# Causal mask of the second attention's row maxima moved from TensorE into a fused VectorE operation; one projection each for keys and queries

### What is the reference?

```python
qkv = h @ attn_w
q, k, v = jnp.split(qkv, 3, axis=-1)
...
q = q * cos + _rotate_half(q) * sin
k = k * cos + _rotate_half(k) * sin
scores = jnp.einsum('bqhd,bkhd->bhqk', q, k) / jnp.sqrt(jnp.float32(D))
causal = jnp.tril(jnp.ones((T, T), dtype=bool))
scores = jnp.where(causal, scores, jnp.float32(-1e+30))
p = jax.nn.softmax(scores, axis=-1)
y = jnp.einsum('bhqk,bkhd->bqhd', p, v).reshape(B, T, C)
return y @ proj_w
```

### What was edited?

In `row_max` the mask matmul is gone. VectorE takes the maximum of each head with one `tensor_tensor_reduce`, which negates the scores, adds the causal mask from SBUF, writes the sums back to the same PSUM columns and accumulates their minimum: one operation per head. Keys and queries are projected once each; VectorE multiplies the projection by cosine, and each half of the partitions by sine into the other half. The sine table is rolled by 64 rows for that. The orders of the steps are new on all engines (not shown in full; the steps themselves are the same otherwise).

```diff
-    x_loaded=16, xn_ready=4, xh_ready=4, xhT_psum=1, h_ready=1, conv_ready=1, qk_psum=4, rope_read=4,
+    x_loaded=16, xn_ready=4, xh_ready=4, xhT_psum=1, h_ready=1, conv_ready=1, qk_psum=2, rope_read=6,
...
+            def masked_min(t, at, dst):
+
+                return v.tensor_tensor_reduce(out=at, in0=at, in1=causal_b[:, T - P * (t + 1):T], scale=-1.0,
+                                              scalar=3e38, op0=ALU.add, op1=ALU.min, accum_out=dst)
+
...
-                    v.tensor_tensor(rope[:, k, :], ps[:, 4, :], (cosT, sinT)[k], ALU.mult).then_inc(rope_read, 1)
-                    if k:
-                        dve.wait_ge(rope_read, count(nn, EARLY["rope_read"], 2 * z + 2))
-                        link_e(v.tensor_tensor(rope[:, 0, :], rope[:, 0, :], rope[:, 1, :], ALU.add))
+                    low, high = slice(0, P // 2), slice(P // 2, P)
+                    v.tensor_tensor(rope[:, 0, :], ps[:, 4, :], cosT, ALU.mult).then_inc(rope_read, 1)
+                    v.tensor_tensor(rope[low, 1, :], ps[high, 4, :], sinT[high, :], ALU.mult).then_inc(rope_read, 1)
+                    v.tensor_tensor(rope[high, 1, :], ps[low, 4, :], sinT[low, :], ALU.mult).then_inc(rope_read, 1)
+                    dve.wait_ge(rope_read, count(nn, EARLY["rope_read"], 3 * z + 3))
+                    link_e(v.tensor_tensor(rope[:, 0, :], rope[:, 0, :], rope[:, 1, :], ALU.add))
...
-                    src = ps[:, 5 + u % 2, 0:k * wd].rearrange("p (k w) -> p k w", w=wd)
-                    v.tensor_reduce(nmx[:, h:h + k, t], src, AX.X, ALU.max, negate=True).then_inc(bmax_ready, 1)
+                    for n in range(k):
+                        ins = masked_min(t, ps[:, 5 + u % 2, n * wd:(n + 1) * wd], nmx[:, h + n, t:t + 1])
+                    ins.then_inc(bmax_ready, 1)
...
-                    mm(ps[:, 4, :], wrot[:, 2 * z + k, :, :].rearrange("c d h -> c (d h)"), hc[:, :],
+                    mm(ps[:, 4, :], wqk[:, z, :, :].rearrange("c d h -> c (d h)"), hc[:, :],
                        start=True, stop=True).then_inc(qk_psum, 1)
...
-                        mm(ps[:, b, o:o + wd], qst[0:SHIFT_ROW, h, tile(t)], kst[0:SHIFT_ROW, h, 0:wd],
-                           start=True, stop=False)
-                        ins = mm(ps[:, b, o + t * P:o + wd], ident_b[:, :], up_b[:, :], start=False, stop=True)
+                        ins = mm(ps[:, b, o:o + wd], qst[0:SHIFT_ROW, h, tile(t)], kst[0:SHIFT_ROW, h, 0:wd],
+                                 start=True, stop=True)
                     ins.then_inc(bs_psum, 1)
```

More of the change, by code:

```diff
@@ L75, in shape_constants @@
     k[:, K_COS:K_COS + T] = np.repeat(np.cos(ang), HEADS, 0)
-    k[:, K_SIN:K_SIN + T] = np.repeat(np.sin(ang) * sign, HEADS, 0)
+    k[:, K_SIN:K_SIN + T] = np.roll(np.repeat(np.sin(ang) * sign, HEADS, 0), P // 2, 0)
     before = np.arange(EXPERTS)[None, :] < np.arange(EXPERTS)[:, None]
@@ L148 @@
[L148 to L177, removed]
@@ L178 @@
-        ("exps", 36), ("exps", 37), ("exps", 38), ("turn_x",), ("transpose_hq", 2), ("attend", 3, 0), ("exps",
-        39), ("exps", 40), ("transpose_hq", 3), ("exps", 41), ("attend", 3, 1), ("exps", 42), ("exps", 43),
-        ("down1",), ("attend", 3, 2), ("attend", 3, 3),
+        ("kq", 0), ("divide", 0), ("v", 0), ("divide", 1), ("kq", 1), ("divide", 2), ("scores", 0, 0),
+        ("scores", 0, 1), ("divide", 3), ("scores", 0, 2), ("join",), ("scores", 0, 3), ("project_y",),
+        ("project_v",), ("kq", 2), ("scores", 1, 0), ("v", 1), ("scores", 1, 1), ("z", 0), ("scores", 1, 2),
@@ new lines @@
+        ("transpose3",), ("scores", 1, 3), ("route",), ("v", 2), ("kq", 3), ("rank",), ("scores", 2, 0),
+        ("scores", 2, 1), ("z", 1), ("scores", 2, 2), ("scores", 2, 3), ("v", 3), ("kq", 4), ("transpose2",),
+        ("keys1",), ("row_max", 0), ("row_max", 1), ("queries1",), ("row_max", 2), ("values1",), ("row_max",
+        3), ("scores", 3, 0), ("row_max", 4), ("scores1", 0), ("row_max", 5), ("row_max", 6), ("scores1", 1),
+        ("row_max", 7), ("row_max", 8), ("scores1", 2), ("row_max", 9), ("row_max", 10), ("scores1", 3),
@@ new lines @@
+        ("row_max", 11), ("row_max", 12), ("scores1", 4), ("scores", 3, 1), ("scores1", 5), ("row_max", 13),
+        ("scores1", 6), ("scores1", 7), ("z", 2), ("scores", 3, 2), ("row_max", 14), ("v", 4), ("row_max",
+        15), ("scores", 3, 3), ("row_max", 16), ("row_max", 17), ("kq", 5), ("row_max", 18), ("row_max", 19),
+        ("row_max", 20), ("scores", 4, 0), ("row_max", 21), ("row_max", 22), ("scores", 4, 1), ("scores", 4,
+        2), ("z", 3), ("scores", 4, 3), ("row_max", 23), ("row_max", 24), ("kq", 6), ("v", 5), ("scores", 5,
@@ new lines @@
+        0), ("row_max", 25), ("row_max", 26), ("scores", 5, 1), ("row_max", 27), ("probs_T1", 0, 0),
+        ("scores", 5, 2), ("probs_T1", 0, 1), ("row_max", 28), ("row_max", 29), ("z", 4), ("scores", 5, 3),
+        ("probs_T1", 0, 2), ("row_max", 30), ("row_max", 31), ("kq", 7), ("probs_T1", 0, 3), ("v", 6),
+        ("scores", 6, 0), ("row_max", 32), ("row_max", 33), ("mix1", 0), ("scores", 6, 1), ("row_max", 34),
+        ("probs_T1", 1, 0), ("scores", 6, 2), ("row_max", 35), ("probs_T1", 1, 1), ("z", 5), ("scores", 6, 3),
@@ new lines @@
+        ("row_max", 36), ("probs_T1", 1, 2), ("v", 7), ("row_max", 37), ("scores", 7, 0), ("probs_T1", 1, 3),
+        ("row_max", 38), ("row_max", 39), ("scores", 7, 1), ("scores", 7, 2), ("mix1", 1), ("scores", 7, 3),
+        ("row_max", 40), ("row_max", 41), ("z", 6), ("row_max", 42), ("row_max", 43), ("sort",), ("z", 7),
+        ("project1",), ("shift_rows",), ("ao",), ("gate", 0), ("exps", 0), ("exps", 1), ("value", 0), ("exps",
+        2), ("gate", 1), ("exps", 3), ("transpose_xq",), ("value", 1), ("turn", 0), ("exps", 4), ("gate1", 0),
@@ new lines @@
+        ("exps", 5), ("transpose1",), ("down", 0), ("exps", 6), ("gate", 2), ("exps", 7), ("attend", 0, 0),
+        ("attend", 0, 1), ("exps", 8), ("exps", 9), ("value", 2), ("exps", 10), ("exps", 11), ("turn", 1),
+        ("attend", 0, 2), ("attend", 0, 3), ("exps", 12), ("up1", 0), ("down", 1), ("exps", 13), ("project",
+        0), ("gate", 3), ("gate1", 1), ("exps", 14), ("value", 3), ("turn", 2), ("up1", 1), ("exps", 15),
+        ("exps", 16), ("down", 2), ("exps", 17), ("exps", 18), ("attend", 1, 0), ("exps", 19), ("exps", 20),
@@ new lines @@
+        ("attend", 1, 1), ("exps", 21), ("exps", 22), ("gate", 4), ("attend", 1, 2), ("attend", 1, 3),
+        ("value", 4), ("turn", 3), ("exps", 23), ("transpose_hq", 0), ("exps", 24), ("down", 3), ("gate", 5),
+        ("exps", 25), ("value", 5), ("turn", 4), ("project", 1), ("gate1", 2), ("exps", 26), ("exps", 27),
+        ("down", 4), ("up1", 2), ("exps", 28), ("gate", 6), ("exps", 29), ("value", 6), ("transpose_hq", 1),
+        ("exps", 30), ("exps", 31), ("attend", 2, 0), ("attend", 2, 1), ("turn", 5), ("exps", 32), ("exps",
@@ L181 @@
+        33), ("gate1", 3), ("down", 5), ("turn", 6), ("up1", 3), ("attend", 2, 2), ("attend", 2, 3), ("exps",
+        34), ("down", 6), ("transpose_hq", 2), ("exps", 35), ("exps", 36), ("turn_x",), ("exps", 37), ("exps",
+        38), ("exps", 39), ("attend", 3, 0), ("exps", 40), ("exps", 41), ("transpose_hq", 3), ("exps", 42),
+        ("exps", 43), ("attend", 3, 1), ("attend", 3, 2), ("down1",), ("attend", 3, 3),
     ],
@@ L183 @@
         ("divide", 0), ("divide", 1), ("divide", 2), ("scores", 0, 0), ("scores", 0, 1), ("divide", 3),
[L184 to L192, removed]
@@ L208 @@
-        ("up1", 3), ("round_h", 3, 0), ("round_h", 3, 1), ("round_h", 3, 2), ("down1",),
+        ("take_over",), ("scores", 0, 2), ("scores", 0, 3), ("project_y",), ("begin",), ("ln3_stats",),
+        ("norm", 0), ("ln3_root",), ("scores", 1, 0), ("scores", 1, 1), ("ln3_apply",), ("ln2_stats",),
+        ("scores", 1, 2), ("scores", 1, 3), ("route",), ("norm", 1), ("place",), ("scores", 2, 0), ("scores",
+        2, 1), ("ln2_root",), ("scores", 2, 2), ("scores", 2, 3), ("ln2_apply",), ("norm", 2), ("row_max", 0),
@@ new lines @@
+        ("row_max", 1), ("row_max", 2), ("values1",), ("row_max", 3), ("row_max", 4), ("row_max", 5),
+        ("row_max", 6), ("row_max", 7), ("row_max", 8), ("row_max", 9), ("row_max", 10), ("row_max", 11),
+        ("scores", 3, 0), ("scores", 3, 1), ("row_max", 12), ("row_max", 13), ("block_max1", 0),
+        ("block_max1", 1), ("running_max1",), ("scores", 3, 2), ("row_max", 14), ("shift1", 3), ("sum1", 0),
+        ("sum1", 1), ("sum1", 2), ("row_max", 15), ("sum1", 3), ("row_max", 16), ("scores", 3, 3), ("row_max",
@@ new lines @@
+        17), ("row_max", 18), ("row_max", 19), ("row_max", 20), ("scores", 4, 0), ("norm", 3), ("ratios1",),
+        ("scores", 4, 1), ("scores", 4, 2), ("row_max", 21), ("row_max", 22), ("scores", 4, 3), ("row_max",
+        23), ("row_max", 24), ("norm", 4), ("scores", 5, 0), ("row_max", 25), ("row_max", 26), ("row_max",
```

(80 more changed lines are left out.)

30 lines of the change are left out of this document (removed), and 17 rows, old and new, of the table act.

### What did one profiled run look like?

One profiled execution on the slowest core, in us unless ns is written; L12 is line 12 of the kernel. 1 busy time (PEld: TensorE's weight loads), 2 busy tenths in 40 slices (PEclk: granted clock), 3 DMA queues, 4 the chain that ended last, 5 costly groups with the idle time before them and its releaser, 6 DMA issues.

```text
span 3561.9 us, 53255 instructions
## 1 busy us (share of the span) xinstructions
PE 3055.1 (86%) x19535; PEld 1694.9 (48%) x19535; DVE 2179.6 (61%) x4810; ACT 1777.2 (50%) x4252; POOL 858.2 (24%) x1140
## 2 busy tenths in 40 slices
PE   2689799898989989898988989898898989898764
PEld 1245455454545545454554545454554645454432
DVE  5554665756666675667667666766667576654442
ACT  0255555465545546555555655555554555555421
POOL 0010222313222131322223132312213231221323
PEclk7699999999999999999999999999999999999965
DMA  4130302021020302002030300103030120200000
GB/s 105 20 45 1 53 2 44 13 31 26 8 49 2 45 13 37 19 11 46 2 46 11 42 15 18 39 2 55 2 44 12 21 36 2 52 2 12 9 12 3
DMA packets 112900, 89.39 MB, mean 25 GB/s; under 512 B 11202, under 2 KB 107268, under 8 KB 112644
## 3 DMA queue, kind: packets, MB, share of 16 engines
q1 hardware_dynamic: 93956, 70.25, 12.6%
q0 software_dynamic: 4096, 8.40, 0.9%
q10 hardware_dynamic: 14592, 7.34, 0.7%
HBM read 27.05 MB, written 16.19 MB: 12 GB/s over the span
## 4 chain that ended last, share of the span: by engine, by line
PE 67%; DVE 16%; ACT 6%; POOL 4%; issue 3%; DMA 2%; SPq 2%; ACTq 0%; POOLq 0%; DVEq 0%
PE ps L1584 8%; PE ps L1601 7%; PE ps L1742 5%; PE ps L1721 4%; PE ps L1822 4%; DVE nma L1210 4%; PE ps L1561 3%; PE ps L1656 3%; PE ps L1574 3%; PE ps L1645 3%; PE ps L1632 3%; PE ps L1623 3%; PE ps L1702 3%; PE ps L1587 2%; DVE dm L1396 2%
## 5 line engine op out<-in xcount | busy, mean ns | idle before, releaser
L877 ACT ACTIVATE share_a<-ps,nma 128x128 f32<-128x128 f32 (+3 forms) x1024 | 530.7, 525 | 493.8 <-DVE nma L1210 457.8
L1210 DVE TENSOR_REDUCE nma<-ps 128x2 f32<-128x256 f32 (+3 forms) x512 | 420.3, 824 | 376.1 <-PE ps L1587 374.0
L945 ACT ACTIVATE share_z<-ps 128x512 f32<-128x512 f32 (+1 forms) x704 | 372.4, 559 | 355.6 <-PE ps L1723 223.0
L1275 DVE TENSOR_REDUCE nmx<-ps 128x1 f32<-128x384 f32 (+3 forms) x704 | 426.6, 634 | 182.5 <-PE ps L1704 180.6
L722 POOL TENSOR_TENSOR vn<-va,rla 128x512 f32<-128x512 f32 x128 | 133.5, 1043 | 1395.9 <-DVE rla L1181 1395.9
L1702 PE MATMUL ps<-kst,qst 96*128 96x128 bf16 (+3 forms) x1024 | 275.3, 319 | 116.0 <-DVE nmx L1275 77.5
L1601 PE MATMUL ps<-share_a,vn 128*64 128x512 f32 (+3 forms) x2048 | 318.2, 454 | 23.5 <-POOL vn L722 22.4
L1721 PE MATMUL ps<-qst,kst 99*128 99x512 bf16 (+3 forms) x1024 | 257.7, 305 | 41.7 <-DMA qst<-share_h 23.7
L798 POOL TENSOR_TENSOR share_s<-share_s 128x352 f32<-128x352 f32 (+1 forms) x80 | 80.4, 1006 | 830.1 <-DVE share_s L1084 830.1
L1584 PE MATMUL ps<-kq_odd 64*128 64x128 f32 (+3 forms) x1024 | 215.2, 497 | 50.0 <-ACT share_a L877 48.1
L1561 PE MATMUL ps<-xnTd,wkqT 128*128 128x512 f32 x512 | 251.0, 613 | 0.0
(11 more groups left out here) (250 smaller groups left out, 5812.2 us busy)
## 6 DMA issues: line engine op xcount, KB each, us to landing
qst<-part SPq DMA_DIRECT2D x144, 128.0 KB
kst<-part SPq DMA_DIRECT2D x144, 128.0 KB
share_r<-h_sorted SPq DMA_DIRECT2D x16, 448.0 KB, 3.5
y_sorted<-share_a ACTq DMA_DIRECT2D x16, 448.0 KB, 3.0
xin<-in_L_attn_x SPq DMA_DIRECT2D x16, 256.0 KB, 3.9
xk<-xn SPq DMA_DIRECT2D x16, 256.0 KB, 16.1
xres<-in_L_attn_x SPq DMA_DIRECT2D x16, 256.0 KB, 13.5
out<-xn SPq DMA_DIRECT2D x16, 256.0 KB, 17.1
```

The costliest lines, as they stand in the source:

```text
L877: activation(pa[:, h % 4, OFF[t]:OFF[t] + P * (t + 1)], ps[:, b + k, 0:P * (t + 1)], ACT.Exp, bias=nma[:, h, t:t + 1], accum_out=la[:, h, ...
L945: activation(pt[:, n % 2, h % 4:h % 4 + k, 0:wd], src, ACT.Exp, scale=SCALE_B)\
L1210: v.tensor_reduce(nma[:, 2 * p:2 * p + 2, t], ps[:, b:b + 2, 0:P * (t + 1)], AX.X, ALU.max, negate=True).then_inc(amax, 1)
L1275: v.tensor_reduce(nmx[:, h:h + k, t], src, AX.X, ALU.max, negate=True).then_inc(bmax_ready, 1)
```

### What were the times without the change?

| | before |
|---|---|
| median of 3 runs | 3572.19 us |
| span of the profiled execution | 3561.9 us |
| TensorE matmul busy | 3055.1 us (86%) |
| VectorE busy | 2179.6 us (61%) |
| ScalarE busy | 1777.2 us (50%) |
| GpSimd busy | 858.2 us (24%) |
| TensorE's share of the chain that ended last | 67% |
| VectorE reductions of `row_max`, 704 | 426.6 us, mean 634 ns on the page |
| mask matmuls of `row_max`, 1024 | 206.6 us, mean 229 ns on the page |

### Did it help?

Run time went down by 3.7%.

| | before | after |
|---|---|---|
| median | 3572.93 us (4 runs, 3565.97 to 3579.13) | 3434.59 us (4 runs, 3430.55 to 3459.17) |
| ratio of the times | | 0.9631, 95% interval 0.9593 to 0.967 |
| span of the profiled execution | 3561.9 us | 3428.7 us |
| TensorE matmul busy | 3055.1 us | 2961.3 us |
| rest of the span on TensorE | 506.8 us | 467.4 us |

The account below looks back on a forecast made before the run. TensorE was taken to set the pace, with VectorE keeping up. About 90 us off TensorE (60 masks, 30 projections), less a fifth, nothing for the orders: 3572 - 72 = 3500 us, range 3430 to 3585.

Parts of the forecast that it names:

- the side named likeliest: Whole kernel: faster was given 0.80, within 0.2% 0.06, slower 0.14.
- the 72 forecast: Whole kernel: TensorE loses about 90 us of work, a fifth of that gain is lost waiting for banks, so 72 us.
- the orders, counted at nothing: New step orders on all engines: the prediction counted no gain for them.
- the mask, counted at 60 us: Row maxima on TensorE: removing 1024 mask matmuls at about 0.06 us of queue each saves 60 us.
- but for a fifth: TensorE's waits for score banks in the row maxima, with longer VectorE units, take back a fifth of its gain.
- The term of 30 us: Second projection of keys and queries on TensorE: dropping 32 products at 0.94 us each saves 30 us.
- VectorE's bill: Row maxima on VectorE: one operation per head costs 502 us against 427 us, 75 us more.
- nearly 100 us: VectorE's total rise: 75 us for row maxima plus 22 us for three rotation products instead of two.
- The feared half rate: Row maxima on VectorE: fused operation at half rate costs some 800 us, kernel about 3640 us; slower overall had 0.14.

### Why was the prediction right in its range and wrong in its reasons?

The forecast was 3500 us, in a range of 3430 to 3585; 3434.59 us lies in it, near its lower end, and faster was the side named likeliest. The gain was 138 us, about twice the 72 forecast, and the sum behind those 72 does not hold. That the range held is in part luck: the orders, counted at nothing, brought more than the mask, counted at 60 us, failed to bring.

**The main cause of the 138 us is the new order of the steps.** With the operations of before and the new orders alone the kernel took 3474.28 us against 3566.66, 92 us less (ratio 0.9737, 0.9707 to 0.9766). With the new operations in the old orders it took 3579.26 us, 12.6 us more (1.0033, 1.0017 to 1.0049). The prediction said "count nothing for the new orders"; that is the step that failed. On top of the new orders, one projection each for keys and queries brought 42 us more (3474.28 to 3432.57 us), and taking the mask off TensorE nothing (3432.57 to 3434.59).

**The mask: 60 us of TensorE's queue were counted, and they are worth nothing.** With the mask matmuls and the plain reduction put back into the changed kernel the time was 3432.57 us, against 3434.59 with the fused operation. The spacing of 0.059 us per matmul was read rightly from the timeline. The error was the next step, that queue time saved on the busiest engine comes off the end but for a fifth. With the masks gone TensorE's busy time fell by only 30.6 us and the rest of its span rose by 29.5. For the rest of the span there are rows: the waits for the row maxima and for the third attention's copies went from 12.6 to 22.5 and from 26.1 to 39.4 us. For the busy time there is the clock: its mean in the two profiles was 0.927 without the masks and 0.937 with them, and the values matmuls of 512 columns took 676 ns on average instead of 644.
**The projections: 30 us were counted, the runs give up to 42 to 48.** With two projections the kernel is 48 us slower with the fused mask (3482.32 against 3434.59 us) and 42 us slower with the mask on TensorE (3474.28 against 3432.57). In both, the two projections stood side by side, and TensorE waited 26.9 us between them; the old order kept that wait at 4.2 us. The term of 30 us may therefore be of the right size, and part of the rest belongs to the place; two projections set apart in the new orders were not tried.

**VectorE's bill was nearly right.** The forecast was 75 us more for the row maxima. The fused operation put in for the plain reduction raised VectorE's busy time from 2146.3 to 2208.5 us, 62 us. A unit of four heads takes 0.99 us of VectorE and not the 1.16 of four two-operand operations end to end, since the next operation starts while the accumulator is read. For both new operations the forecast was nearly 100 us; in the old orders they raised VectorE's busy time by 95 us (2179.6 to 2274.6). In the changed kernel it rose by only 28.9 us, because in the new orders two other operations, a subtraction of 56 elements and a normalization, became 102 us shorter in all (76.8 to 12.7 and 55.7 to 17.8 us). The feared half rate did not come: 711 ns for 512 columns, against 690 for an ordinary two-operand operation. But in the old orders even this bill showed: TensorE's wait for row maxima rose from 77.5 to 89.5 us.

**How the orders pay.** They are not a sum of small gains. With the new operations and the new order in the first half of a pass only (first attention, row maxima, third attention), the kernel took 3575.35 us, 4 us better than with none; with the second half only (experts, transposed scores) 3531.84, 47 better; with both 3434.59, 145 better. The first half cuts TensorE's waits for row maxima and, at the scores, for exponentials from 89.5 and 53.0 to 21.2 and 9.7 us (another wait for exponentials, 18.6 us, appears at the first attention's projections), but gathers lost time at the place where the halves meet. There the row maxima must go through a transposition, VectorE and a DMA before the transposed scores start. In the old second half TensorE waits for that DMA, 62.3 us in 16 waits, and runs at a lower clock: the mean granted clock of the runs was 0.909 to 0.914. The new second half puts the first attention's output projection, 7.41 us of independent work, over the DMA. Moving that projection and one gate matmul back behind the first transposed scores, with nothing else changed, cost 102 us (3536.8 us). Its wait for the DMA was 100.8 us, where the changed kernel has 3.8.

The trace shows what the clock does there.
**What stays open.** The output projection ahead of the transposed scores is not enough by itself. Put there in the kernel with the new operations and only the new first half, it gave 18 us, because TensorE next waited 54.4 us for the normalized input; put there in the kernel before it gave nothing (3575.99 us). How the rest of the gain divides among the later steps of the second half was not tried. Nor was the effect of the two shorter VectorE operations tried alone.

### What carries over to other kernels?

A busy share of 86% on one engine doesn't make its queue time the price of its work: put the removed work back into the new order before you credit it, and run the new order with the old work. When steps are packed tighter in one stretch, look at the next serial chain (transposition, vector work, DMA, first use) and keep a block of independent matmuls for it, as long as the chain. Moving a block into one hole can merely open the next, so read the list of waits again after each move.

### What did the runs show of the hardware that was not expected?

- With less work in its queue TensorE's remaining work became slower. With the 1024 mask matmuls replaced by the fused VectorE operation the mean granted clock of the runs went from 0.936 to 0.938 down to 0.919 to 0.927, and a values matmul of 512 columns from 644 to 676 ns. Whether the missing matmuls or VectorE's longer units bring the clock down was not separated.
- After 3.64 us without a matmul, 16 values matmuls take 4.07 us in the changed kernel, at a mean granted clock of 0.57; without such a gap, 2.37 us at 1.00 (at 1653.28 us of the same trace). The gap comes once per pass, 57.0 us in all, and in 15 of the 16 passes the matmuls behind it took more than 3.3 us. It is listed as issue and comes behind the transpositions of `sort`, which then reads seven expert numbers into registers; that the reading makes it was not tried. The order of before has the values matmuls ahead of `sort` and no such row.
- One VectorE subtraction of 56 elements took 4.8 us on average in the old first half (16 of them, 76.8 us) and 0.79 us in the new. In a pass of the kernel before it ran from 1669.33 to 1674.27 us, and ended with the last of GpSimd's four subtractions, at 1674.19. The Trainium skill, in "SBUF — State Buffer", section "Who interferes with whom", says that a VectorE instruction with two SBUF inputs contends with a GpSimd instruction that reads SBUF; this row fits that. In the new order GpSimd is at work too when the subtraction runs (1600.03 to 1600.83 us, with GpSimd until 1606.33), but there it ended with the first of GpSimd's four (1598.86 to 1600.76). So the overlap alone does not decide its length, and why it was held over one operation here and several there is open.
- The fused operation has two records, the operation (323 ns for 128 columns) and a read of the accumulator (141 ns); from one head to the next the starts are 0.25 us apart.
